# A sandwich layer on eight cores: queries moved earlier, the selection cast on ScalarE, sums in place of means, a longer warm-up

## The chip, the cores and the metric

The kernel runs on the 8 cores of one Trainium2 chip, the same program on each with its own eighth of the rows. No core waits for another. The metric is the device time in microseconds of the slowest core. The engines of a core are TensorE (PE in the profile), VectorE (DVE), ScalarE (ACT), GpSimd (POOL) and SyncE (SP), which issues the DMAs.

## What is computed

Two sequences of 1024 rows by 128 go through causal attention with 16 heads that share one key/value head of width 64 (a null key stands in front), and then through a mixture of 8 experts of which each row takes two, plus a shared expert. Both parts lie between two layernorms and are added to the residual:

```python
def attn(x, Wq, Wkv, null_kv, Wout):
    q = (x @ Wq).reshape(b, n, HEADS, DIM_HEAD).transpose(0, 2, 1, 3) * scale
    kv = concatenate([null_kv, x @ Wkv])                  # keys and values are the same
    sim = where(causal_mask, mask_value, einsum('bhid,bjd->bhij', q, kv))
    return einsum('bhij,bjd->bhid', softmax(sim), kv) ... @ Wout
def ffn(x, ...):
    comb = top-2 of softmax(x @ gate_w.T), scattered over 8 experts
    y = sum over e of comb[:, e] * (silu(x @ w1[e]) * (x @ w3[e])) @ w2[e]
    return y + (silu(x @ sw1) * (x @ sw3)) @ sw2
x = x + _layernorm(attn(_layernorm(x), Wq, Wkv, null_kv, Wout))
x = x + _layernorm(ffn(_layernorm(x), ...))
```

## The kernel before

Each core owns 256 rows (every fourth of its sequence) and computes the keys of all 1024. Five engine programs are written out by hand. Their order is fixed; they meet only at semaphores.

**Start.** SyncE loads the keys' rows in three pieces (`keys_loaded`), then `wide_sb` (identity matrix, key weights, gate weights; `wide_loaded`), query weights, masks, up-projection chunks, the own rows, the output weights and the selection matrix (`sel_raw`, which lies in the space of `heads_out`). TensorE runs `keep_warm(WARM[0])`, 12 matmuls whose result nobody reads, while it waits. VectorE takes row statistics (L1244, L1144), ScalarE the square root (`deviations`, L523), VectorE the reciprocal (L1250) and the normalized tiles (L1265; two of eight on ScalarE, L591). TensorE turns them (L939), ScalarE and VectorE split the turned tokens into a high and a low part (L541, L1149), and TensorE computes keys (L944) and the first queries (L754). In ScalarE's program the cast of the key weights, which waits for `wide_loaded`, stands ahead of the first square root.

**Attention.** The 16 heads go in four quads. A quad has 5 steps (6 in the first and the last). In step `s`, TensorE first makes the scores of step `s + 1` (L816 high part, L820 low part, L823 mask), then up to two uses of a shared PSUM bank, then weighs the values with the probabilities of step `s` (`weigh`, L872), and then the other uses of the step. The uses of quad `q` are written in `FIRST_FILL` (quad 0) and `FILL`. They are 14 "max" units of the next quad (scores for the row maximum, L772 and L775), reduced by VectorE one by one (L1165); "mt", which turns the maxima (L783) so that VectorE can write them as rows (`spread_rows`, L1187), for which the next quad's first low scores wait; "den", the denominators of the quad before (L789), used by `normalize_quad` (L1195 to L1211); and "q", the queries of the quad after next (L754). The high part of the queries is copied by ScalarE (L548), the low part by VectorE (`low_queries`, L1156). All uses share MB = 3 banks in turn, so use `n` waits until VectorE has read use `n - 3`. The first "max" unit of a quad also waits for that quad's low queries. In quad 0 and quad 1 "q" is the last use of the quad, and VectorE works off its uses in the same order.

**Other work of VectorE.** At the head of quad 1, `find_mean` (L1225 a sum, L1226 a multiplication by 1/D) runs for `w_mean` and `x_mean`. Before the first `normalize_quad`, at the end of quad 1, VectorE casts the selection matrix into `sel` (L1308), 40 partitions by 1792; `heads_out` is free only after it.

**Other work of ScalarE.** It computes the exponentials (L638, L645), copies the outputs of a quad (L576), the queries (L548, L554) and the high part of the weights (L559, L569).

**End.** Projection (L920), two norms, the gate, then 23 pieces of the experts with the gate widened over the partitions (`widen`, L1110), and the last norm.

Of the kernel before, what the change touches and what calls it, by code (L numbers as in the profile page):

```python
# [15 lines left out]
P = 128  # L16
# [45 lines left out]
def sandwich_layer(nc, x_own, x_keys, wq, wide_f, wide_b, wout, w_up, sw2, w2, select, out):  # L62
# [17 lines left out]
    E = select.shape[0] - 32  # L80
# [128 lines left out]
    with ExitStack() as ctx:  # L209
# [3 lines left out]
        def sem(name):  # L213
            return ctx.enter_context(nc.semaphore(name))
# [39 lines left out]
        x_mean, x_rest = sb("x_mean", [P, TB, 1]), sb("x_rest", [P, TB, D])  # L254
        x1_rest, x1 = sb("x1_rest", [P, TB, D]), sb("x1", [P, TB, D])
        w_mean, take_mean = sb("w_mean", [P, PAIRS, 1]), sb("take_mean", [P, P])
# [3 lines left out]
        comb_t = sb("comb_t", [32 + E, TOK], F32R)  # L260
        sel = sb("sel", [32 + E, GATES, P], F32R)

        sel_raw = heads_out[:].rearrange("p a n -> p (a n)")[0:32 + E, 0:GATES * P]
# [39 lines left out]
        x1_ready, x1_done = sem("x1_ready"), sem("x1_done")  # L303
        eps_ready, tables_set = sem("eps_ready"), sem("tables_set")
# [76 lines left out]
        LAG = 10  # L381
# [66 lines left out]
        def _(pool):  # L448
# [58 lines left out]
            pool.wait_ge(x1_ready, TB)  # L507
            pool.tensor_tensor(x1[:], x1_rest[:], x_mean[:].broadcast_to([P, TB, D]), ALU.add).then_inc(x1_done, 1)
# [11 lines left out]
        def _(act):  # L520
# [60 lines left out]
            act.wait_ge(wide_loaded, 16)  # L581
            act.activation(wkv_hi[:], wkv_raw, ACT.Copy).then_inc(weights_high, 1)
            act.activation(minus_ident[:, DH:2 * DH], ident[0:DH, 0:DH], ACT.Copy, scale=-1.0).then_inc(minus_ready, 1)
            deviations(1, 0, KB // 2)
            act.wait_ge(wq_loaded, 16)
            act.activation(wq_hi[:, 0:QW], wq_raw[:, 0:QW], ACT.Copy).then_inc(weights_high, 1)

            for h in range(2):
# [4 lines left out]
                if h == 0:  # L593
                    deviations(2, KB // 2, KB // 2)
            act.activation(kf[:, 0:1], null_col[0:DH, :], ACT.Copy, scale=K_SCALE).then_inc(kv_copied, 1)
            act.activation(k_hi[:, 0:1], null_col, ACT.Copy, scale=K_SCALE).then_inc(kv_high, 1)
            for h in range(2):
                high_tokens(1 + h, xk_hi[:, h * CH:(h + 1) * CH], scores[:, 0, h, :])
# [30 lines left out]
            for s, (q, parts) in enumerate(steps):  # L629
# [40 lines left out]
            load_table(2, ACT.Sqrt)  # L670

# [461 lines left out]
        def _(dve):  # L1133
# [89 lines left out]
            def find_mean(mean, src):  # L1223

                link(dve.tensor_reduce(mean, src, AX_X, ALU.add))  # L1225
                link(dve.tensor_scalar(mean, mean, 1.0 / D, None, ALU.mult))  # L1226
# [59 lines left out]
            for q in range(QUADS - 1):  # L1286
                if q == 1:

                    dve.wait_ge(wout_loaded, 16)
                    find_mean(w_mean[:], wout_sb[:])  # L1290
                    dve.wait_ge(own_loaded, 16)
                    find_mean(x_mean[:], x_sb[:])
                for pos in range(start[q + 1] - start[q]):
                    for kind, of, i in fill_of(q).get(pos, []):
                        if kind == "q":
                            low_queries(of)
# [179 lines left out]
```

## Time and profile before

| | us |
|---|---|
| median of two timed runs | 145.08 (144.0 and 146.17) |
| profiled execution, its time | 144.69 |
| its span, slowest core (core 1) | 142.9 |
| spans of the eight cores | 137.2 to 142.9 |

| engine, core 1 | busy us | share | instructions |
|---|---|---|---|
| TensorE matmul | 126.8 | 89% | 815 |
| VectorE | 96.0 | 67% | 221 |
| ScalarE | 79.8 | 56% | 169 |
| GpSimd | 78.0 | 55% | 80 |

The span runs from the first to the last instruction of a core. The time of the execution is 1.8 us more than the span of its slowest core. A matmul's busy time includes its way through the array, so the start-to-start distance says more than the duration.

### The profile page before, as it was taken

The page shows a single profiled execution, that of the slowest core. Times are in us where ns is not written, and L with a number is a line of the kernel's source. Part 1 is how long each engine was busy: PE and PEld are TensorE (multiplying, and loading weights), DVE is VectorE, ACT ScalarE, POOL GpSimd, SP SyncE. Part 2 cuts the span into 40 slices and gives each one's busy share as a digit, 9 for nine tenths or more (in the row PEclk, how much of TensorE's full clock was granted, in tenths as well). Part 3 has the DMA queues.
Part 4 walks back from the last instruction along what each step waited for, and adds up shares of the span by engine and source line. Part 5 has one row for each costly group of instructions (what it writes and reads, how often), then busy time and mean ns, then how long its engine had stood idle before and what let it go on. Part 6 is the DMA issues. An engine that isn't in the chain of part 4 may idle for free.

```text
span 142.9 us, 2359 instructions; the slowest of 8 cores (137.2 to 142.9 us)
## 1 busy us (share of the span) xinstructions
PE 126.8 (89%) x815; PEld 87.9 (62%) x815; DVE 96.0 (67%) x221; ACT 79.8 (56%) x169; POOL 78.0 (55%) x80
## 2 busy tenths in 40 slices
PE   7729999989999399893999899999979999999980
PEld 2116656646666256452366456577849888999960
DVE  6375365776779936799245798366575646799942
ACT  4046766785448053248125923525377677896672
POOL 6032450495998748960067881906940199566900
PEclk9975799999999959999569999999999999999999
DMA  3899993043030400000000000000000000000001
GB/s 81 188 240 263 320 282 114 0 112 110 0 82 33 108 0 0 0 0 0 5 2 0 0 0 0 5 0 0 0 2 5 0 0 0 5 2 0 0 0 37
DMA packets 6429, 7.13 MB, mean 50 GB/s; under 512 B 362, under 2 KB 5546, under 8 KB 6418
## 3 DMA queue, kind: packets, MB, share of 16 engines
q1 hardware_dynamic: 6418, 6.99, 18.2%
q8 instruction: 6, 0.10, 0.3%
q14 instruction: 5, 0.04, 0.1%
HBM read 6.86 MB, written 0.13 MB: 49 GB/s over the span
## 4 chain that ended last, share of the span: by engine, by line
PE 59%; DVE 15%; POOL 8%; issue 6%; ACT 5%; DMA 4%; SPq 1%; POOLq 1%; DVEq 0%
PE misc L772 10%; PE o_ps L872 9%; POOL probs L516 8%; PE scores L1077 6%; PE scores L816 5%; PE scores L820 5%; DMA wide_sb<-wide_f 4%; DVE q_split L1156 3%; PE misc L872 2%; DVE sel L1308 2%; DVE m_part L1165 2%; PE misc L775 2%; PE scores L929 2%; PE misc L1110 2%; PE scores L939 1%
## 5 line engine op out<-in xcount | busy, mean ns | idle before, releaser
L413 POOL TENSOR_TENSOR psums<-psums,probs 128x512 f32<-128x512 f32 (+6 forms) x27 | 29.8, 1105 | 21.4 <-issue 11.6
L1165 DVE TENSOR_REDUCE m_part<-misc 128x1 f32<-128x258 f32 (+5 forms) x56 | 25.6, 497 | 17.9 <-PE misc L775 12.7
L645 ACT ACTIVATE probs<-scores 128x512 f32<-128x512 f32 (+3 forms) x20 | 15.3, 771 | 25.7 <-PE scores L823 19.8
L516 POOL TENSOR_TENSOR probs<-probs,comb_wide 128x256 f32<-128x256 f32 x22 | 17.8, 837 | 12.9 <-ACT comb_wide L715 8.7
L772 PE MATMUL misc<-keys_both,q_split 128*128 128x384 f32 (+10 forms) x56 | 19.6, 410 | 5.1 <-DVE q_split L1156 2.9
L772 PEld LDWEIGHTS misc<-keys_both,q_split 128*128 128x128 f32 (+1 forms) x56 | 11.0, 209 | 11.5 <-issue 4.0
L816 PE MATMUL scores<-q_split,keys_both 128*128 128x512 f32 (+3 forms) x48 | 17.7, 399 | 0.0
L820 PE MATMUL scores<-q_hi,keys_both 128*128 128x512 f32 (+3 forms) x48 | 16.6, 371 | 0.0
L1378 DVE TENSOR_TENSOR q_split<-probs,q_hi 128x256 fp32r<-128x256 f32 (+1 forms) x24 | 14.1, 608 | 3.1 <-ACT q_hi L703 3.0
L461 POOL TENSOR_TENSOR wu_lo<-wu_raw,wu_hi 128x752 fp32r<-128x752 f32 x8 | 14.3, 1790 | 3.0 <-ACT wu_hi L559 3.0
L872 PE MATMUL o_ps<-probs,v_sb 128*64 128x256 f32 (+6 forms) x108 | 13.9, 373 | 0.0
L872 PEld LDWEIGHTS o_ps<-probs,v_sb 128*64 128x64 f32 x108 | 7.1, 142 | 6.8 <-issue 5.2
L1372 DVE TENSOR_TENSOR probs<-xk_sb,scores 128x256 f32<-128x256 f32 (+1 forms) x23 | 9.2, 411 | 2.1 <-ACT xk_sb L692 2.1
L703 ACT ACTIVATE q_hi<-probs 128x256 fp32r<-128x256 f32 (+1 forms) x24 | 9.4, 414 | 1.6 <-POOL probs L516 1.6
L816 PEld LDWEIGHTS scores<-q_split,keys_both 128*128 128x128 f32 x48 | 9.2, 202 | 1.2 <-issue 0.5
L820 PEld LDWEIGHTS scores<-q_hi,keys_both 128*128 128x128 f32 x48 | 9.6, 202 | 0.6 <-issue 0.2
L1077 PE MATMUL scores<-xo_hi,wu_hi 128*128 128x256 f32 (+1 forms) x46 | 9.8, 295 | 0.0
L692 ACT ACTIVATE xk_sb<-scores 128x256 f32<-128x256 f32 (+1 forms) x23 | 8.5, 379 | 1.7 <-PE scores L1077 1.3
L1077 PE MATMUL scores<-xo_lo,wu_hi 128*128 128x256 f32 (+1 forms) x46 | 9.2, 282 | 0.0
L1077 PE MATMUL scores<-xo_hi,wu_lo 128*128 128x256 f32 (+1 forms) x46 | 9.2, 280 | 0.0
L638 ACT ACTIVATE psums<-scores 128x512 f32<-128x512 f32 (+1 forms) x6 | 4.4, 741 | 7.0 <-PE scores L823 3.7
L537 ACT ACT_TABLE_LOAD x6 | 7.7, 1283 | 0.8 <-PEq L1465 0.7
(193 smaller groups left out, 269.7 us busy)
## 6 DMA issues: line engine op xcount, KB each, us to landing
wu_raw<-w_up SPq DMA_DIRECT2D x8, 376.0 KB, 6.3
wout_sb<-wout SPq DMA_DIRECT2D x1, 512.0 KB, 9.5
psums<-wq SPq DMA_DIRECT2D x1, 384.0 KB, 7.3
heads_out<-select SPq DMA_DIRECT2D x1, 280.0 KB
xk_sb<-x_keys SPq DMA_DIRECT2D x2, 128.0 KB, 3.0
xk_sb<-x_keys SPq DMA_DIRECT2D x1, 256.0 KB, 5.4
wide_sb<-wide_f SPq DMA_DIRECT2D x1, 136.5 KB, 5.8
psums<-wq SPq DMA_DIRECT2D x1, 128.0 KB, 5.6
```

The costliest lines, as they stand in the source:

```text
L413: eng.tensor_tensor(acc, acc, probs[:, step_no[s] % NPB, off:off + w], ALU.add).then_inc(summed, 1)
L461: pool.tensor_tensor(wu_lo[:, :, chunk(c)], wu_raw[:, c % NRAW, :, :], wu_hi[:, :, chunk(c)].bitcast(F32), ALU.subtract).then_inc(up_low, 1)
L516: pool.tensor_tensor(hidden[0:rows, i % NH, :], hidden[0:rows, i % NH, :], comb_wide[0:rows, gate, :], ALU.mult).then_inc(scaled, 1)
L645: done = act.activation(probs[:, step_no[s] % NPB, 0:total(parts) - first], step_cols(s)[:, first:total(parts)], ACT.Exp)
L703: act.activation(hidden_hi[0:rows, i % NHS, :], hidden[0:rows, i % NH, :], ACT.Copy).then_inc(hidden_high, 1)
L772: mm = pe.matmul(bank[:, 0:n], q_split[rows, q % QB, g * P:(g + 1) * P], k_hi[rows, c0:c0 + n], start=True, stop=True)
L816: pe.matmul(dst, k_hi[:, kb * P:(kb + 1) * P], q_split[:, q % QB, cols], start=first, stop=False, skip_group_check=True)
L820: mm = pe.matmul(dst, k_lo[:, kb * P:(kb + 1) * P], q_hi[:, par, cols], start=False, stop=True, skip_group_check=True)
L872: mm = pe.matmul(bank[odd * DH:(odd + 1) * DH, dst], v_sb[:, kb, :], parity_of(src, odd), start=kb == 0 and (t0 == 0 or q == QUADS - 1), s ...
L1077: mm = pe.matmul(up_bank(i)[0:rows, m, :], weights[:, m, c0:c0 + rows], tokens[:], start=m == 0 and weights is wu_hi and tokens is xo_hi, ...
L1165: dve.tensor_reduce(m_part[:, g, slot:slot + 1], misc[:, use_no["max", q, i] % MB, 0:n], AX_X, ALU.max).then_inc(unit_max, 1)
L1378: dve.tensor_tensor(hidden_lo[0:rows, i % NHS, :], hidden[0:rows, i % NH, :], hidden_hi[0:rows, i % NHS, :].bitcast(F32), ALU.subtract).th ...
```

## The change

Queries: in quad 0, "q" goes from the last step (position 5) to the end of position 3; in the other quads from the end of position 3 to the end of position 1. ScalarE copies their high part in the step after. VectorE makes their low part two uses later than TensorE's order has it. The selection matrix is cast by ScalarE in step 5 (the last of quad 0), and its low half starts at row 64, so it has 72 partitions and the DMA brings 72 rows. `find_mean` is gone: VectorE takes only the sums, subtracts sum/D with one `scalar_tensor_tensor`, and ScalarE forms `x_mean` near the end. The warm-up has 24 matmuls. In ScalarE's start the first square root stands ahead of the wait for `wide_loaded`, the query weights come after the second square root, and the first cast of turned tokens stands ahead of the null key.

```diff
-    FIRST_FILL = {1: ["max"] * 3, 2: ["max"] * 5, 3: ["max"] * 5, 4: ["max"] * 1, 5: ["mt", "q"]}
-    WARM = (12, 3, 1, 8, 3, 1)
-    FILL = {0: ["max"] * 4, 1: ["max"] * 5, 2: ["max"] * 5, 3: ["mt", "den", "q"], 4: []}
+    FIRST_FILL = {1: ["max"] * 3, 2: ["max"] * 5, 3: ["max"] * 5 + ["q"], 4: ["max"] * 1, 5: ["mt"]}
+    WARM = (24, 3, 1, 8, 3, 1)
+    FILL = {0: ["max"] * 4, 1: ["max"] * 5 + ["q"], 2: ["max"] * 5, 3: ["mt", "den"], 4: []}
...
-        comb_t = sb("comb_t", [32 + E, TOK], F32R)
-        sel = sb("sel", [32 + E, GATES, P], F32R)
+        comb_t = sb("comb_t", [DH + E, TOK], F32R)
+        sel = sb("sel", [DH + E, GATES, P], F32R)
...
-        LAG = 10
+        LAG, SEL_AT, LOW_LATER = 10, 5, 2
...
             pool.wait_ge(x1_ready, TB)
+            pool.wait_ge(mean_ready, 1)
...
-            act.wait_ge(wide_loaded, 16)
-            act.activation(wkv_hi[:], wkv_raw, ACT.Copy).then_inc(weights_high, 1)
-            act.activation(minus_ident[:, DH:2 * DH], ...)
-            deviations(1, 0, KB // 2)
-            act.wait_ge(wq_loaded, 16)
-            act.activation(wq_hi[:, 0:QW], wq_raw[:, 0:QW], ACT.Copy).then_inc(weights_high, 1)
...
+            deviations(1, 0, KB // 2)
+            act.wait_ge(wide_loaded, 16)
+            act.activation(wkv_hi[:], wkv_raw, ACT.Copy).then_inc(weights_high, 1)
+            act.activation(minus_ident[:, DH:2 * DH], ...)
+            normalized(0)
+            deviations(2, KB // 2, KB // 2)
+            act.wait_ge(wq_loaded, 16)
+            act.activation(wq_hi[:, 0:QW], wq_raw[:, 0:QW], ACT.Copy).then_inc(weights_high, 1)
+            normalized(1)
+            high_tokens(1, xk_hi[:, 0:CH], scores[:, 0, 0, :])
             act.activation(kf[:, 0:1], ...)
             act.activation(k_hi[:, 0:1], ...)
-            for h in range(2):
-                high_tokens(1 + h, xk_hi[:, h * CH:(h + 1) * CH], scores[:, 0, h, :])
+            high_tokens(2, xk_hi[:, CH:], scores[:, 0, 1, :])
...
-                ahead = pos == start[q + 1] - start[q] - 1
-                due = fill_of(q).get(pos, [])[:None if ahead else 2] + fill_of(q).get(pos - 1, [])[2:]
-                for kind, of, _ in due:
+                for kind, of, _ in fill_of(q).get(pos - 1, []):
                     if kind == "q":
                         high_queries(of)
+                if s == SEL_AT:
+                    act.wait_ge(sel_loaded, 16)
+                    act.activation(sel[:].rearrange("e g n -> e (g n)"), sel_raw, ACT.Copy).then_inc(sel_ready, 1)
...
             load_table(2, ACT.Sqrt)
+            act.wait_ge(x_summed, 1)
+            act.activation(x_mean[:], x_sum[:], ACT.Copy, scale=1.0 / D).then_inc(mean_ready, 1)
...
-            def without_mean(dst, src, mean, rows):
-                return dve.tensor_tensor(dst, src, mean.broadcast_to([P, rows, D]), ALU.subtract)
+            def without_mean(dst, src, total, rows):
+                return dve.scalar_tensor_tensor(out=dst, in0=total.broadcast_to([P, rows, D]), scalar=-1.0 / D, in1=src,
+                                                op0=ALU.mult, op1=ALU.add)
...
-                    find_mean(w_mean[:], wout_sb[:])
+                    link(dve.tensor_reduce(w_sum[:], wout_sb[:], AX_X, ALU.add))
                     dve.wait_ge(own_loaded, 16)
-                    find_mean(x_mean[:], x_sb[:])
+                    dve.tensor_reduce(x_sum[:], x_sb[:], AX_X, ALU.add).then_inc(x_summed, 1)
+                    dve.wait_ge(x_summed, 1)
+                work = [use for pos, made in sorted(fill_of(q).items()) for use in made]
+                for use in [use for use in work if use[0] == "q"]:
+                    at = work.index(use)
+                    work.insert(at + LOW_LATER, work.pop(at))
...
-                            if of == 0:
-                                dve.wait_ge(sel_loaded, 16)
-                                dve.tensor_copy(sel[:].rearrange("e g n -> e (g n)"), sel_raw).then_inc(sel_ready, 1)
```

## Rows read from the trace of the kernel before

**Rows 1.** Spans and granted TensorE clock by core.

```profile
core 1: 142.9 us, clock 0.938
core 2: 137.2 us, clock 0.973
core 3: 139.9 us, clock 0.958
```

**Rows 2.** Chain that ended last, core 1: start us, us, what.

```profile
43.82 1.23 DVE w_mean L1225
45.07 1.05 DVE w_mean L1226
...
46.60 2.06 DVE x_mean L1226
...
61.07 2.93 DVE sel L1308
...
66.54 0.69 DVE q_split L1156
```

**Rows 3.** TensorE's waits, timeline of core 1: start, us, instruction, [idle before <-releaser].

```profile
49.03 0.39 PE L772 MATMUL misc<-keys_both,q_split 128*128 128x256 f32 x1 [2.17 <-DVE m_part L1165]
...
59.32 0.39 PE L783 MATMUL misc<-wide_sb,m_all 128*8 128x128 f32 x2 [0.55 <-DVE m_all L1173]
...
68.00 0.47 PE L772 MATMUL misc<-keys_both,q_split 128*128 128x130 f32 x1 [2.27 <-DVE q_split L1156]
```

**Rows 4.** The same timeline of core 3.

```profile
67.75 0.33 PE L772 MATMUL misc<-keys_both,q_split 128*128 128x130 f32 x1 [2.27 <-DVE q_split L1156]
...
69.66 0.36 PE L772 MATMUL misc<-keys_both,q_split 128*128 128x256 f32 x1
...
78.40 0.39 PE L783 MATMUL misc<-wide_sb,m_all 128*8 128x128 f32 x2 [0.54 <-DVE m_all L1173]
```

**Rows 5.** Timeline of core 2: the warm-up, the cast, TensorE's restart behind it.

```profile
0.98 5.30 PE L929 MATMUL misc<-key_scale 128*128 128x512 bf16 x12 [0.98 <-POOL eps_sb L450]
...
59.87 1.18 DVE L1308 CAST sel<-heads_out 40x1792 fp32r<-40x1792 f32 x1
...
65.05 0.33 PE L772 MATMUL misc<-keys_both,q_split 128*128 128x130 f32 x1 [0.52 <-DVE q_split L1156]
```

**Rows 6.** Stretches of core 1: window, length, TensorE busy, granted clock, DMA.

```profile
10.00:13.00 3.00, 3.00 (x11) 0.50 1.02 296
...
50.00:52.00 2.00, 2.00 (x10) 0.54 0.00 0
...
70.00:72.00 2.00, 2.00 (x8) 0.50 0.00 0
...
114.00:120.00 6.00, 6.00 (x38) 1.00 0.00 0
```

**Rows 7.** The start on core 1, timeline.

```profile
0.98 5.11 PE L929 MATMUL misc<-key_scale 128*128 128x512 bf16 x12 [0.98 <-POOL eps_sb L450]
...
7.13 0.87 DVE L1244 BATCH_NORM_STATS2 stats<-xk_sb 128x6 f32<-128x128 f32 x4 [1.44 <-DMA xk_sb<-x_keys]
8.02 0.31 ACT L582 ACTIVATE wkv_hi<-wide_sb 128x128 fp32r<-128x128 f32 x1 [5.78 <-DMA wide_sb<-wide_f]
...
8.70 0.18 DVE L1250 RECIPROCAL rstd<-std 128x4 f32<-128x4 f32 x1 [0.69 <-ACT std L523]
...
10.00 2.12 PE L939 MATMUL scores<-wide_sb,xn 128*128 128x128 f32 x8 [3.91 <-DVE xn L1265]
...
16.75 0.33 PE L772 MATMUL misc<-keys_both,q_split 64*128 64x130 f32 x1
```

**Rows 8.** The end of quad 0 on core 1, timeline of TensorE and VectorE.

```profile
40.42 0.39 PE L783 MATMUL misc<-wide_sb,m_all 128*8 128x128 f32 x2
...
40.84 1.29 DVE L1187 TENSOR_TENSOR q_hi<-misc,wide_sb 8x512 fp32r<-8x512 f32 x2 [0.48 <-PE misc L783]
```

**Rows 9.** ScalarE's instructions grouped by line and shape, core 1.

```profile
L645 ACT ACTIVATE probs<-scores 128x1024 f32<-128x1024 f32 x8 | 8.2, 1027 | 16.6 <-PE scores L823 15.5 <-PE scores L820 1.2
```

More of the change, by code:

```diff
@@ L592, in _ @@
                                    scale=rstd[:, t:t + 1]).then_inc(norm_act, 1)
[L593 to L594 removed]
+            deviations(1, 0, KB // 2)
+            act.wait_ge(wide_loaded, 16)
+            act.activation(wkv_hi[:], wkv_raw, ACT.Copy).then_inc(weights_high, 1)
+            act.activation(minus_ident[:, DH:2 * DH], ident[0:DH, 0:DH], ACT.Copy, scale=-1.0).then_inc(minus_ready, 1)
+            normalized(0)
[4 more added lines that the diff above has]
+            high_tokens(1, xk_hi[:, 0:CH], scores[:, 0, 0, :])
             act.activation(kf[:, 0:1], null_col[0:DH, :], ACT.Copy, scale=K_SCALE).then_inc(kv_copied, 1)
             act.activation(k_hi[:, 0:1], null_col, ACT.Copy, scale=K_SCALE).then_inc(kv_high, 1)
[L597 to L598 removed]
+            high_tokens(2, xk_hi[:, CH:], scores[:, 0, 1, :])
             act.wait_ge(wq_rest_loaded, 16)
@@ L1289, in _ @@
                     dve.wait_ge(wout_loaded, 16)
-                    find_mean(w_mean[:], wout_sb[:])
+                    link(dve.tensor_reduce(w_sum[:], wout_sb[:], AX_X, ALU.add))
                     dve.wait_ge(own_loaded, 16)
-                    find_mean(x_mean[:], x_sb[:])
[L1293 to L1296, printed above, removed]
-                        elif kind == "max":
-                            maxima(of, i)
-                            if i == U - 1:
-                                whole_maxima(of)
-                        elif kind == "mt":
-                            for half in range(2):
-                                spread_rows(of, half)
-                        elif kind == "den":
-                            if of == 0:
-                                dve.wait_ge(sel_loaded, 16)
-                                dve.tensor_copy(sel[:].rearrange("e g n -> e (g n)"), sel_raw).then_inc(sel_ready, 1)
-                            normalize_quad(of)
+                    dve.tensor_reduce(x_sum[:], x_sb[:], AX_X, ALU.add).then_inc(x_summed, 1)
[4 more added lines that the diff above has]
+                    work.insert(at + LOW_LATER, work.pop(at))
+                for kind, of, i in work:
+                    if kind == "q":
+                        low_queries(of)
+                    elif kind == "max":
+                        maxima(of, i)
+                        if i == U - 1:
+                            whole_maxima(of)
+                    elif kind == "mt":
+                        for half in range(2):
+                            spread_rows(of, half)
+                    elif kind == "den":
+                        normalize_quad(of)
             def reciprocals(n, done, end):
@@ L1418 @@
     patterns = gate_patterns(E, HID)
-    select = np.zeros((32 + E, len(patterns), P), np.float32)
+    DH = np.asarray(L0_attn_null_kv).shape[0]
+    select = np.zeros((DH + E, len(patterns), P), np.float32)
     for g, owner in enumerate(patterns):
-        for half in (0, 32):
+        for half in (0, DH):
             select[half + owner, g, np.arange(P)] = 1
@@ L1431 @@
     null = np.asarray(L0_attn_null_kv)
-    DH = null.shape[0]
     spans_f, spans_b = wide_parts(P, DH, E, KB, QH, GQ)
```

20 lines of the change are left out of this document (9 added, 11 removed).

## The prediction

> **What bounds the kernel now.** I read the spans by core first. They differ by 5.7 us though all cores run the same program, and the longer the span, the lower the mean granted clock [rows 1]. So time is lost to TensorE's clock, and not equally. The chain of waits says that TensorE carries the kernel. From 28 us on it leaves TensorE for long only twice, at 43.8 and at 61.1 [rows 2]. TensorE's timeline shows these as its long waits in the quads, 2.17 and 2.27 us [rows 3]. The first stands behind the two means on VectorE, the second behind the cast of the selection and the queries of quad 3. The windows show the second cost: after each wait the granted clock is at 1.2 GHz for some microseconds [rows 6]. From the start of the second stretch on core 1 (68.00) to its end are 74.9 us; on core 3, where the clock stayed at full after the same wait, 139.9 - 67.75 = 72.15 [rows 1, 3, 4]. So this fall cost 2.7 us, over about 6 us at the lower level, some 0.45 us for each. The first fall I price the same way: from the fourth "max" unit of quad 1 to L783 core 1 takes 59.32 - 49.03 = 10.29 us, core 3 takes 78.40 - 69.66 = 8.74 for the same work in quad 2 [rows 3, 4]: 1.55 us. Core 2 shows what the cast alone does: there it took 1.18 us instead of 2.93, TensorE waited 0.52 instead of 2.27, and the rest took 137.2 - 65.05 = 72.15 [rows 1, 2, 5]. At the start the same thing stands: TensorE ends its 12 warm-up matmuls at 6.1, is idle for 3.91 us, and then turns tokens and computes keys at 1.2 GHz [rows 6, 7].
>
> **The start.** ScalarE now takes the first square root when the statistics are there, not behind the load of `wide_sb` that releases it at 8.02. VectorE's next obstacle is its own third load of keys, whose statistics end at 8.00. So the reciprocal comes at 8.02 instead of 8.70: 0.68 us [rows 7]. Moving the null key behind the first token cast gives another 0.1 to 0.2; I take 0.1. Moving the query weights behind the second square root costs nothing: the turning of the tokens hides them and their low part on GpSimd; without that cover it would take back at most what the square root gave. The turned tokens are wanted from 9.3 us. The warm-up must be over by then. Its 12 matmuls took 5.11 us, 0.43 apart, which is 512 columns at 1.2 GHz [rows 7]. If the clock rises near 6 us, 24 of them are over at 0.98 + 12 x 0.43 + 12 x 0.22 = 8.8; if it never rises, at 11.3. I take the first, because core 1's twelve took 5.11 us and core 2's 5.30 [rows 5, 7], so on core 1 the last ones already ran faster. TensorE then has no idle time and keeps 2.4 GHz. From the first turned tile to L772 at 16.75 it streams 8 tiles of 128 columns at about 0.27 each, six matmuls of 512 and six of 256 [rows 7]: 4608 columns of L944 and L754, 3.84 us at 1.2 GHz, 1.92 at 2.4. Two of the 512s lie partly beside ScalarE's second token cast. I count 1.5 us there and 0.3 for the tiles. Sum 0.68 + 0.1 + 1.5 + 0.3 = 2.6 us. Bounds: 0.7 (only the square root) and 3.0. Everything behind follows, since nothing in the quads waits for a load.
>
> **The means.** The two multiplications go, 1.05 + 2.06 us of VectorE. The two sums stay, 1.23 + 0.43 [rows 2]. VectorE is back at the maxima 3.1 us earlier, more than TensorE's wait of 2.17 [rows 3], so the wait and the low clock behind it go: 2.17 + 1.55 = 3.72 us. The subtraction in the form of one instruction is of 128x1024 and 128x256 as before, in a place where VectorE waits anyway. The multiplication for `x_mean` on ScalarE falls in its idle time before the projection's result, after a table load; its reader on GpSimd comes two norms later.
>
> **The cast.** 2.93 us leave VectorE. On ScalarE it is one pass of 1792 elements: between 1.03 us (the row for 1024) and 1.80 (that row scaled) [rows 9]. I take 1.75, nearer the scaled end, since only a small fixed part of an instruction doesn't grow with its columns. The Trainium skill, in "ScalarE: Activation LUTs", puts an ACTIVATE with immediate scale at 186 ns + 0.833 ns per element, which would be 1.68; for 1024 it gives 1.04, and the trace agrees with 1.03. Queued behind it are the exponentials of quad 1's first step. L783 comes at 40.42 [rows 8] plus 0.97 for the queries ahead of it, 41.4, and ScalarE ends quad 0's exponentials near 42. So the cast ends near 43.7 and the new exponentials near 44.7. TensorE goes from 41.4 through scores (2.0 us with the wait below), `weigh` 0.8, scores 1.3 and two units 0.4, and wants them at 45.9. The cast is hidden with 1.2 us to spare, which is also what VectorE's 2.93 in place of 1.75 would use up. The 72 rows come in a burst of loads that is over long before step 5. The loads behind them on SyncE's queue (up-projection and down-projection weights) slip a little and are wanted later than they land; a slip of under 1 us is all that 32 more rows can make by the rate of 260 to 300 GB/s [rows 6]. The widening matmuls have the same columns, so nothing changes there.
>
> **The queries.** Their TensorE work moves and doesn't shrink. At the end of quad 0 it covered the wait for the maxima's rows. Without it, the low scores of quad 1 wait for `spread_rows`, 1.29 us in two halves that start 0.42 after L783 [rows 8]. TensorE has two high matmuls of 512 columns (0.46 us) for this time. The second half ends 1.73 after L783, and I get 0.66 us of new net wait. Quad 0 also gets a short wait of 0.35 where "q" needs a bank whose maximum VectorE has not yet read. In quad 1 the queries are filled 0.9 us after they start. ScalarE's copies end at 2.15, VectorE first takes two maxima of 512 columns, which are filled near 2.4 and 2.6, until 3.5, and then the two low parts of 0.7 each [rows 2] until 4.95. TensorE does scores, two units and `weigh` until 3.75, then needs the queries' bank: 1.2 us of new wait, between 0 (if `weigh` or the scores run longer) and 2.2. The bank of "q" costs 0.1. Against this, quad 3's first unit at 68.00 no longer waits: the cast is gone and the low queries were done in quad 1. VectorE's denominators still wait for ScalarE's copy of quad 1's outputs, but TensorE has two units and 1 us of `weigh` to do meanwhile. So 2.27 us and the low clock behind it go [rows 3].
>
> **The sum**, on core 1: 142.9 - 2.6 - 3.72 - 2.27 - 2.7 + 0.66 + 0.35 + 1.2 + 0.1 = 133.9 us. Core 3, with no second fall, gives 139.9 - 2.6 - 3.72 - 2.27 + 2.31 = 133.6. I expect the cores to lie closer together. Around the span lie 1.8 us (144.69 - 142.9), which gives 135.7 against 144.69. The runs' median of 145.08 is 0.4 above the profiled execution, so I say 136.0.
>
> **Rivals.**
> 1. *A new wait takes the clock as well.* The wait for the low queries in quad 1 comes out near 2.2 us, and the clock falls behind it as behind the old ones [rows 3, 6]. For it: the path over ScalarE and VectorE has five steps in a row. Against it: waits of 0.55 took nothing, nor did the 0.52 of core 2 [rows 3, 5], and mine is half of 2.2. Price 1.0 + 1.55: 138.5.
> 2. *The warm-up is in the way.* If the clock rises late, 24 matmuls at 0.43 end at 11.3, 2 us after the tiles are wanted. The start then gains about nothing: 136.0 + 2.6 = 138.6. Against it: the end of the 12 on core 1 [rows 7].
> 3. *The waits only change their name.* ScalarE or the 3 banks hold TensorE in both quads for about as long, and the falls of the clock stay. Only the start and a little of the waits is gained, 145.1 - 2.6 = 142.5 or more. Against it: VectorE loses 6 us of work in the two places, which is more than both waits [rows 2, 3].
> 4. *Slower: the denser stream loses the clock.* With TensorE busy nearly all the time on all cores, a die could be granted less than full speed. At 0.45 us for each us at 1.2 GHz, the gain of 9 us is used up after 20 us at the lower level in the quads or the experts, and 2% slower is reached after 27; 30 us there give 149.5. Against it: in the experts all engines of all cores are already dense, and the granted clock is 1.00 [rows 6]. The Trainium skill, "TensorE: Matmul & The Clock Gate", in Part 1, says that a die drops to 13/16 of the clock once three of its cores run dense matmuls. By that rule some 100 us of matmuls would take 16/13 of their time, and the kernel would need about 159 us. No row here shows such a level, before the change or in its densest part.
>
> **Chances and range.** Forecast 0.66 (134.0 to 137.5), rival 1 0.14, rival 2 0.10, rival 3 0.07, rival 4 0.03. The range of 133.8 to 139.5 reaches from the forecast with no new wait in quad 1 and the full start gain to just above the first two rivals. A measurement of this kernel tells about 2% from no change, 142.2 to 148.0. Faster by more: the forecast and rivals 1 and 2, 0.90; within: rival 3, 0.07; slower: rival 4, 0.03.
>
> **What would show it.** Right: no TensorE wait over 1.5 us between 28 and 90 us; the granted clock at 1.00 from about 7 us to the end on every core; L772's first unit near 14 us instead of 16.75; spans within 2 us of each other; a wait of about 1.2 us in quad 1 released by L1156, and one of about 0.7 at the first scores of quad 1 released by L1187. Wrong: a window at 0.50 after 10 us, a first turned tile later than 10 us, or TensorE waiting on ScalarE's exponentials behind the cast.

## The result and the profile after

| | before | after |
|---|---|---|
| median of the timed runs | 145.23 (10 runs, 143.92 to 151.9) | 137.8 (11 runs, 136.71 to 140.68) |
| ratio | | 0.950 (95% interval 0.944 to 0.955) |
| profiled execution, its time | 144.69 | 136.96 |
| span of its slowest core | 142.9 (core 1) | 135.0 (core 5) |

The kernel is 5% faster. 136.0 was predicted, 1.8 us too little; 137.8 lies in the full range of 133.8 to 139.5, but 0.3 us above the range of the forecast itself, 134.0 to 137.5. Medians here are over all runs of a kernel, ratios over the undisturbed ones only, so the two need not agree to the last tenth. In the changed kernel every line number is 6 higher where this text compares them (L778 was L772).

The spans of the changed kernel by core, with the granted clock [rows 1]:

```profile
core 1: 133.8 us, clock 0.978
core 2: 131.9 us, clock 0.991
...
core 5: 135.0 us, clock 0.978
core 6: 131.6 us, clock 0.995
core 7: 134.5 us, clock 0.987
```

TensorE's timeline of its core 1 (start, us, instruction, [idle before <-releaser]), with all its waits over 0.2 us up to 60 us [rows 3, 7]:

```profile
0.97 7.32 PE L935 MATMUL misc<-key_scale 128*128 128x512 bf16 x24 [0.97 <-POOL eps_sb L451]
8.89 0.89 PE L945 MATMUL scores<-wide_sb,xn 128*128 128x128 f32 x4 [0.59 <-DVE xn L1267]
10.41 0.85 PE L945 MATMUL scores<-wide_sb,xn 128*128 128x128 f32 x4 [0.63 <-DVE xn L1267]
...
14.44 0.33 PE L778 MATMUL misc<-keys_both,q_split 64*128 64x130 f32 x1
...
28.69 0.33 PE L778 MATMUL misc<-keys_both,q_split 128*128 128x130 f32 x1 [0.65 <-DVE q_split L1162]
...
36.34 0.99 PE L760 MATMUL misc<-early 128*128 128x256 f32 x6 [0.25 <-DVE m_part L1171]
...
40.58 0.47 PE L826 MATMUL scores<-q_hi,keys_both 128*128 128x512 f32 x1 [0.21 <-DVE q_hi L1193]
...
54.57 0.73 PE L778 MATMUL misc<-keys_both,q_split 128*128 128x384 f32 x3 [1.43 <-DVE q_split L1162]
56.67 0.59 PE L789 MATMUL misc<-wide_sb,m_all 128*8 128x128 f32 x2 [0.55 <-DVE m_all L1179]
```

The waits of 2.17 and 2.27 us are gone. The warm-up ends 0.59 us before the first turned tile, where 3.91 us were idle, and L778 stands at 14.44, not at 16.75 [rows 7]. A new wait of 1.43 us stands at 54.57. Behind 60 us no wait is over 0.9 us. The windows of the same core (window, length, TensorE busy, granted clock, DMA) show what that wait did [rows 6]:

```profile
10.00:13.00 3.00, 2.48 (x12) 1.00 1.01 251
...
56.00:60.00 4.00, 3.45 (x16) 0.57 0.00 0
```

and the same windows of core 2, where the wait is as long:

```profile
10.00:13.00 3.00, 3.00 (x16) 1.00 1.11 295
...
56.00:60.00 4.00, 3.91 (x23) 1.00 0.00 0
```

The clock fell behind this wait on cores 1, 3, 4 and 5, and stayed on 0, 2, 6 and 7. The length of the idle time alone does not decide it: in the kernel before, the clock fell behind the wait of 2.17 us on all eight cores, but behind the later one, 2.26 to 2.29 us on seven cores, on cores 0, 1 and 5 only.

To see where the time went I cut the cores into stages, start to start, from TensorE's timelines. The stages are: T, the first 128x130 unit of 128 partitions (28.69 on core 1); the end of quad 0 (L783, after: L789), of quad 1, of quad 2; the experts' first matmul (L1077, after: L1083); the first of the down-projection; the end.

| us | before | after |
|---|---|---|
| T, slowest core and core 1 | 31.0, 31.0 | 30.7, 28.7 |
| T to the end of quad 0 | 9.41 | 10.63 |
| quad 1 | 18.90 | 17.36 |
| quad 2 | 17.56 / 19.32 / 22.06 (cores 2 / 3 / 1) | 16.11, with a fall of the clock 17.5 to 17.8 |
| then to the experts' first matmul | 25.5 | 25.5 |
| experts up to the first down-projection | 11.48 | 9.45 to 9.55 |
| the rest | 24.5 | 24.6 to 24.7 |
| T to the end | 107.3 to 111.9 | 103.7 to 105.5 |

### The profile page after: what moved, and what is told of

It reads as the page before. It is cut to its first block, busy times and chain, and to the rows that moved or that the text cites. A ratio compares the mean times of both kernels' runs of the same rounds, so it can differ in the third digit from the quotient of the medians.

```text
span 135.0 us, 2383 instructions; the slowest of 8 cores (131.6 to 135.0 us)
## 1 busy us (share of the span) xinstructions
PE 123.3 (91%) x827; PEld 84.8 (63%) x827; DVE 90.8 (67%) x218; ACT 81.2 (60%) x171; POOL 78.8 (58%) x80
## 4 chain that ended last, share of the span: by engine, by line
PE 61%; POOL 11%; DVE 10%; issue 6%; DMA 4%; ACT 4%; POOLq 1%; SPq 1%; DVEq 0%
POOL probs L518 11%; PE o_ps L878 10%; PE misc L778 9%; PE scores L822 7%; PE scores L826 6%; DMA xk_sb<-x_keys 4%; PE scores L1083 3%; DVE m_part L1171 3%; PE misc L795 3%; PE misc L878 2%; PE misc L760 2%; PE misc L781 2%; PE scores L935 2%; DVE q_split L1162 2%; PE scores L829 2%
## 5 line engine op out<-in xcount | busy, mean ns | idle before, releaser
L518 POOL TENSOR_TENSOR probs<-probs,comb_wide 128x256 f32<-128x256 f32 x22 | 18.5, 874 | 10.5 <-ACT comb_wide L721 8.4
L778 PE MATMUL misc<-keys_both,q_split 128*128 128x384 f32 (+10 forms) x56 | 18.1, 385 | 2.1 <-DVE q_split L1162 2.1
L822 PE MATMUL scores<-q_split,keys_both 128*128 128x512 f32 (+3 forms) x48 | 17.2, 389 | 0.0
L826 PE MATMUL scores<-q_hi,keys_both 128*128 128x512 f32 (+3 forms) x48 | 16.0, 359 | 0.2 <-DVE q_hi L1193 0.2
L462 POOL TENSOR_TENSOR wu_lo<-wu_raw,wu_hi 128x752 fp32r<-128x752 f32 x8 | 14.3, 1791 | 3.0 <-ACT wu_hi L561 3.0
L1381 DVE TENSOR_TENSOR q_split<-probs,q_hi 128x256 fp32r<-128x256 f32 (+1 forms) x24 | 14.9, 642 | 1.2 <-ACT q_hi L709 1.2
L778 PEld LDWEIGHTS misc<-keys_both,q_split 128*128 128x128 f32 (+1 forms) x56 | 10.1, 193 | 7.5 <-issue 3.0
L1083 PE MATMUL scores<-xo_hi,wu_hi 128*128 128x256 f32 (+1 forms) x46 | 9.7, 291 | 0.5 <-DVE probs L1375 0.5
L826 PEld LDWEIGHTS scores<-q_hi,keys_both 128*128 128x128 f32 x48 | 9.1, 191 | 1.2 <-issue 0.9
L935 PE MATMUL misc<-key_scale 128*128 128x512 bf16 x27 | 8.8, 496 | 1.0 <-POOL eps_sb L451 1.0
L1083 PE MATMUL scores<-xo_lo,wu_hi 128*128 128x256 f32 (+1 forms) x46 | 9.1, 279 | 0.0
L1083 PE MATMUL scores<-xo_hi,wu_lo 128*128 128x256 f32 (+1 forms) x46 | 9.1, 279 | 0.0
```

Of the source, the lines that this page charges most:

```text
L462: pool.tensor_tensor(wu_lo[:, :, chunk(c)], wu_raw[:, c % NRAW, :, :], wu_hi[:, :, chunk(c)].bitcast(F32), ALU.subtract).then_inc(up_low, 1)
L518: pool.tensor_tensor(hidden[0:rows, i % NH, :], hidden[0:rows, i % NH, :], comb_wide[0:rows, gate, :], ALU.mult).then_inc(scaled, 1)
L778: mm = pe.matmul(bank[:, 0:n], q_split[rows, q % QB, g * P:(g + 1) * P], k_hi[rows, c0:c0 + n], start=True, stop=True)
L822: pe.matmul(dst, k_hi[:, kb * P:(kb + 1) * P], q_split[:, q % QB, cols], start=first, stop=False, skip_group_check=True)
L826: mm = pe.matmul(dst, k_lo[:, kb * P:(kb + 1) * P], q_hi[:, par, cols], start=False, stop=True, skip_group_check=True)
L935: pe.matmul(bank.rearrange("p (j n) -> p j n", j=CH // P), some, some.unsqueeze(1).broadcast_to([P, CH // P, P]), start=True, stop=True, s ...
```

## Experiments

Each is an edit of the changed kernel, if nothing else is said. The times of the changed kernel beside them are those above.

### The queries in their old places

```diff
-    FIRST_FILL = {... 3: ["max"] * 5 + ["q"], 4: ["max"] * 1, 5: ["mt"]}
-    FILL = {..., 1: ["max"] * 5 + ["q"], ..., 3: ["mt", "den"], 4: []}
-    LAG, SEL_AT, LOW_LATER = 10, 5, 2
+    FIRST_FILL = {... 3: ["max"] * 5, 4: ["max"] * 1, 5: ["mt", "q"]}
+    FILL = {..., 1: ["max"] * 5, ..., 3: ["mt", "den", "q"], 4: []}
+    LAG, SEL_AT, LOW_LATER = 10, 5, 0
...
```

ScalarE's copies of the high part go back to their old steps too.

> The changed kernel with the queries back in the last uses of quads 0 and 1, and their low part in TensorE's order. Theory A (the gain in the quads comes from the work taken off VectorE; the place of the queries is worth little, and its new wait costs what it saves): the wait of 1.43 us in quad 1 is gone, a wait of about 0.8 us stands at the first unit of quad 3 instead, no fall of the clock in most cores, and the time is 0 to 1.5 us below the changed kernel's 137.8. Theory B (the move is what removed the second wait): TensorE waits about 2 us before quad 3's first unit, the clock falls behind it in some cores, and the time is 139.5 to 141.

135.73 us, ratio 0.936 (0.930 to 0.943). T to the end is 102.1 to 102.3 us on every core, no wait behind the queries, no fall of the clock in the quads. One wait is new; TensorE's timeline of its core 1:

```profile
43.49 1.08 PE L880 MATMUL o_ps<-psums,v_sb 128*64 128x512 f32 x4 [0.83 <-ACT o_sb L578]
```

It is a wait for ScalarE's copy of quad 0's outputs, which stands behind the cast (the expectation of the last run calls them quad 1's). Even with it the old places are better, by 1.6 us on a core whose clock stayed and by 3.3 on one where it fell. Moving the queries was a loss.

### The low queries not postponed

```diff
-    LAG, SEL_AT, LOW_LATER = 10, 5, 2
+    LAG, SEL_AT, LOW_LATER = 10, 5, 0
```

> The changed kernel with the low queries in TensorE's order (LOW_LATER 0), that is two maxima earlier. Theory A (the 1.43 us wait in quad 1 is VectorE's two maxima of 0.58 us ahead of the low queries, and the fall of the clock at 56 us comes from this wait): wait below 0.3 us, granted clock 1.00 from 50 to 62 us on all cores, a new wait of about 0.4 us at L789 in quad 0, time 1 to 2.5 us below 137.8. Theory B (the wait is set by the path over ScalarE): it shrinks by less than 0.5 us and the time stays within 0.5 us.

136.91 us, ratio 0.943 (0.939 to 0.947). The interval overlaps that of the changed kernel, so the traces decide. The wait of 1.43 and the fall behind it are gone. The waits that came in its place, on core 1:

```profile
39.27 0.39 PE L789 MATMUL misc<-wide_sb,m_all 128*8 128x128 f32 x2 [0.73 <-DVE m_all L1179]
...
55.13 0.38 PE L789 MATMUL misc<-wide_sb,m_all 128*8 128x128 f32 x2 [0.29 <-DVE m_all L1179]
```

T to the end is 103.1 us. So the wait comes from the postponing of two uses, and taking that away saves 0.6 us and the fall. With the old places it was 102.2, so the early queries cost 0.9 us even without the postponing.

### Five idle matmuls inside the new wait

```diff
                     weigh(s)
+                if q == 1 and pos == 2:
+                    keep_warm(5, scores[:, s % 2, 1, :])
```

> The changed kernel with five warm-up matmuls of 512 columns (1.1 us) in the 1.43 us wait of quad 1, so the wait stays as long but TensorE is not idle in it. Theory A (the fall of the clock at 56 us in half of the cores is a price of this wait): no window under 1.00 between 50 and 62 us, from the fifth matmul to the end of the span every core takes what the cores without a fall take (about 103.8 us from quad 1's first unit), slowest core 1 to 1.7 us faster. Theory B (the fall comes with the work behind it, or with the 0.55 us wait): it stays in about half of the cores and the time stays at 137.8.

Core 1, as before for these rows:

```profile
53.89 1.25 PE L935 MATMUL scores<-key_scale 128*128 128x512 bf16 x5
...
55.38 0.74 PE L778 MATMUL misc<-keys_both,q_split 128*128 128x384 f32 x3 [0.24 <-DVE q_split L1164]
```

The clock stays at 1.00 from 56 to 60 us on every core, and T to the end is 103.8 on every core. So the fall came from the idle time, and costs 1.4 to 1.7 us where it comes (quad 2 takes 17.5 to 17.8 us with it, 16.11 without). But the median, 137.95 us, didn't move: in this run the clock fell on five cores between 10 and 17 us, and their T of up to 32.1 set the end. Removing the fall at 56 us gained nothing in this run, as the start decided which core was last.

### The start: 12 warm-up matmuls; ScalarE's old order

```diff
-    WARM = (24, 3, 1, 8, 3, 1)
+    WARM = (12, 3, 1, 8, 3, 1)
```

> The changed kernel with 12 warm-up matmuls. Theory A (the longer warm-up keeps the clock up through the tokens and keys): TensorE idles about 3 us ahead of the first turned tile, windows at 0.50 between 9 and 15 us on most cores, the first L778 near 16 us instead of 14.4 on core 1, time 1.5 to 2 us above 137.8. Theory B (the start is set by loads and VectorE, so the warm-up's length changes nothing): within 0.5 us of 137.8.

139.24 us, ratio 0.949 (0.944 to 0.954), an interval that holds the changed kernel's own ratio: inconclusive as a time. The windows of its slowest core, core 1, show the mechanism, the clock low where core 1 of the changed kernel has 1.00:

```profile
7.00:10.00 3.00, 0.39 (x2) 0.53 0.97 234
10.00:13.00 3.00, 2.63 (x11) 0.50 1.04 274
13.00:16.00 3.00, 3.00 (x11) 0.50 1.01 198
```

All cores agree on this. In the three profiled kernels with 12 warm-up matmuls (the kernel before, its edit further down and this run) the clock fell between 7 and 19 us on all eight cores; in the ten with 24, on one to five of eight. But the slowest core gained nothing by it: its first unit for the row maximum (L772 in the kernel before, L778 in the changed one) came at 16.75, 16.80 and 17.80 us with 12, and at 16.44 to 18.14 us with 24.

The other run of the start has ScalarE wait for `wide_sb` ahead of the first square root again, and puts the query weights and the null key back:

```diff
-            deviations(1, 0, KB // 2)
             act.wait_ge(wide_loaded, 16)
             ...
+            deviations(1, 0, KB // 2)
+            act.wait_ge(wq_loaded, 16)
```

> The changed kernel with ScalarE's start in the order of before (key weights, square root, query weights, first normalized tile; null key ahead of the token casts). Theory A (the first square root no longer waits for wide_sb): the reciprocal L1252 comes about 0.7 us later on cores where wide_sb lands after the statistics, the whole kernel 0.3 to 1 us later. Theory B (loads of keys and VectorE's statistics set the start, the square root is not late): no difference beyond 0.3 us.

137.92 us, that of the changed kernel. The order does what it was made for: here the reciprocal starts 0.2 to 0.9 us after the third statistics end, and in the changed kernel as they end. But it has no effect on the time that these runs can tell, as the first units of L778 lie between 13.29 and 16.44 us on the cores of one execution of the changed kernel.

### The multiplications back on VectorE

```diff
-                    link(dve.tensor_reduce(w_sum[:], wout_sb[:], AX_X, ALU.add))
+                    find_mean(w_sum[:], wout_sb[:])
...
-                    dve.tensor_reduce(x_sum[:], x_sb[:], AX_X, ALU.add).then_inc(x_summed, 1)
+                    find_mean(x_mean[:], x_sb[:])
...
```

The subtraction takes its old form again, and ScalarE no longer forms `x_mean`.

> The changed kernel with the two multiplications by 1/D back on VectorE. Theory A (this work was the first wait): TensorE waits about 2 us at the fourth unit of quad 1 (L778, released by L1171), the two TENSOR_SCALAR take about 1 and 2 us again although their tiles have 8 and 2 columns, the clock falls behind the wait, and from quad 1's first unit to the end it takes 107 to 107.6 us where the change takes 103.8 without a fall; time about 3.5 us above 137.8. Theory B (another use fills the gap): under 1 us.

138.02 us, and 103.8 us from T to the end where the clock stayed, as in the changed kernel: no cost that shows. My theory fell. VectorE's timeline of its core 1:

```profile
45.84 0.17 DVE L1229 TENSOR_SCALAR w_sum<-w_sum 128x8 f32<-128x8 f32 x1
46.05 0.42 DVE L1228 TENSOR_REDUCE x_mean<-x_sb 128x2 f32<-128x256 f32 x1
46.51 0.17 DVE L1229 TENSOR_SCALAR x_mean<-x_mean 128x2 f32<-128x2 f32 x1
```

The same two instructions took 1.05 and 2.06 us before [rows 2]. What differs is GpSimd. Here it ends L462 at 45.84, just when the first multiplication starts, and begins its next instruction at 47.45, as the exponentials that it adds come later from ScalarE, behind the cast. Its timeline in the kernel before, core 1:

```profile
44.30 1.78 POOL L461 TENSOR_TENSOR wu_lo<-wu_raw,wu_hi 128x752 fp32r<-128x752 f32 x1
46.55 2.60 POOL L413 TENSOR_TENSOR psums<-psums,probs 128x896 f32<-128x896 f32 x2 [0.48 <-ACT probs L645]
```

Its L461 ends at 46.08, VectorE's first multiplication at 45.07 + 1.05 = 46.12. The first of the two L413 took 2.07 us by the view of the tile and ended at 48.62, VectorE's second multiplication at 46.60 + 2.06 = 48.66. Each ended when the GpSimd instruction that had begun before it ended. That asked for a test of its own.

### The kernel before, with the multiplications cut into other pieces

An edit of the kernel before, not of the changed one:

```diff
-                link(dve.tensor_scalar(mean, mean, 1.0 / D, None, ALU.mult))
+                n = mean.shape[1]
+                for c0, c1 in ((0, n - 1), (n - 1, n)):
+                    link(dve.tensor_scalar(mean[:, c0:c1], mean[:, c0:c1], 1.0 / D, None, ALU.mult))
```

> The kernel before with the two multiplications by 1/D cut into odd numbers of columns: 7 and 1 for w_mean, 1 and 1 for x_mean. The arithmetic is the same, in four instructions and not two. Then each of the four takes 0.1 to 0.3 us though GpSimd works beside them as before, VectorE is back at the maxima about 2.2 us earlier, the first wait of TensorE in quad 1 (2.17) and the low clock behind it go, and the kernel takes 1.5 to 3.7 us less than before: about 142. Theory B: any instruction of VectorE waits there for GpSimd. Then the four take 3 us or more together, the wait stays or grows, and the time is that of before or up to 2 us longer.

137.71 us, ratio 0.950 (0.943 to 0.958): this cut alone gives as much as the whole change. Its timeline of core 1 (VectorE, GpSimd), and the view of the two tiles (ns min/median/max):

```profile
45.12 1.23 DVE L1228 TENSOR_SCALAR w_mean<-w_mean 128x7 f32<-128x7 f32 x2
46.38 0.42 DVE L1225 TENSOR_REDUCE x_mean<-x_sb 128x2 f32<-128x256 f32 x1
46.84 0.34 DVE L1228 TENSOR_SCALAR x_mean<-x_mean 128x1 f32<-128x1 f32 x2
```

```profile
44.35 1.78 POOL L461 TENSOR_TENSOR wu_lo<-wu_raw,wu_hi 128x752 fp32r<-128x752 f32 x1
46.59 2.63 POOL L413 TENSOR_TENSOR psums<-psums,probs 128x896 f32<-128x896 f32 x2 [0.47 <-ACT probs L645]
```

```profile
L1228 DVE TENSOR_SCALAR w_mean<-w_mean x2: 154/596/1037, 45.1 to 46.2; 128x7 f32<-128x7 f32 x1, 128x1 f32<-128x1 f32 x1
...
L1228 DVE TENSOR_SCALAR x_mean<-x_mean x2: 153/154/154, 46.8 to 47.0; 128x1 f32<-128x1 f32 x2
```

GpSimd works as before. The three single columns took 0.15 us each, the last two of them in the middle of its L413. The 7 columns still took 1.04 us, to the end of L461 at 46.13. So theory A holds in that not every instruction waits, and fell in its "odd": the single column escapes, 7 columns don't. The Trainium skill, "SBUF — State Buffer", in "Who interferes with whom", says that a VectorE instruction in a two-port mode and a GpSimd instruction exclude each other, that the one issued first keeps the shared ports for the whole instruction, and that a TENSOR_SCALAR can enter such a mode; the ends at 46.12 and 48.66 agree with it.

Both waits shrank, by TensorE's timeline of this core:

```profile
47.56 0.39 PE L772 MATMUL misc<-keys_both,q_split 128*128 128x256 f32 x1 [0.67 <-DVE m_part L1165]
...
63.57 0.33 PE L772 MATMUL misc<-keys_both,q_split 128*128 128x130 f32 x1 [0.86 <-DVE q_split L1156]
```

The second one shrank though the cast was not touched: it took 1.52 us in place of 2.93 [rows 2], as it now came at another moment of GpSimd's work. The windows 48 to 50 and 64 to 66 us are at 1.00, so both falls are gone, and T to the end is 104.6 to 104.7 us on all cores, against 107.3 to 111.9.

### The cast back on VectorE, with early and with late queries

```diff
-                if s == SEL_AT:
-                    act.wait_ge(sel_loaded, 16)
-                    act.activation(sel..., sel_raw, ACT.Copy).then_inc(sel_ready, 1)
...
+                        if of == 0:
+                            dve.wait_ge(sel_loaded, 16)
+                            dve.tensor_copy(sel..., sel_raw).then_inc(sel_ready, 1)
```

The first run has this edit alone:

> The changed kernel with the cast of the selection back on VectorE ahead of the first normalize_quad (72 partitions), queries early. Theory A (cast and late queries together made the second wait; with the queries early, TensorE has units and weigh to do while VectorE casts): a wait of 0.3 to 0.8 us at the fourth unit of quad 2, no fall of the clock from it, time at most 0.8 us above 137.8. Theory B (the cast alone makes the wait): a wait of about 2 us with a fall of the clock in some cores, 2 us or more above 137.8.

137.51 us, as the changed kernel. The cast took 2.50 us on core 1 and up to 2.75 on the others, and nothing in quad 2 waits for it. The second run has it together with the queries in their old places:

> The kernel q_late (queries in their old places) with the cast back on VectorE as well: of the change only the means, the warm-up and the start are left. Theory A (cast on VectorE and late queries together make the second wait, and each of the two edits alone removes it): the wait of about 2.3 us before quad 3's first unit is back, behind it the clock falls in some cores, and the time is 2 to 4 us above q_late's 135.7. Theory B (the cast costs nothing in itself): within 0.8 us of q_late.

135.19 us (134.91 to 135.91), as fast as the cast on ScalarE with late queries (135.73). My theory fell again. VectorE's and TensorE's timeline of its core 1:

```profile
56.47 1.61 DVE L1313 CAST sel<-heads_out 72x1792 fp32r<-72x1792 f32 x1
```

```profile
62.09 0.33 PE L777 MATMUL misc<-keys_both,q_split 128*128 128x130 f32 x1 [0.95 <-DVE q_split L1161]
```

In quad 1 nothing waits, though the cast is not on ScalarE and GpSimd works at the time of the old multiplications as it did before: quad 1 takes 14.96 us against 18.90. So the first wait had two remedies, and either alone is enough: taking the multiplications away (this run), or, as the timeline of the run with the multiplications back shows it, delaying GpSimd's additions by the cast on ScalarE.

For the cast, I had counted the 2.93 us of before as work. Here the cast came first, and it was GpSimd that waited; its timeline of this core:

```profile
57.22 1.00 POOL L489 TENSOR_TENSOR psums<-psums,probs_edge 8x32 f32<-8x32 f32 x1
58.17 1.78 POOL L462 TENSOR_TENSOR wu_lo<-wu_raw,wu_hi 128x752 fp32r<-128x752 f32 x1
```

L489 takes 0.26 us where nothing is beside it; here it took 1.00. That costs nothing, as nobody waits for GpSimd there.

### The low gates at row 32 again, with 40 and with 72 rows

```diff
-        comb_t = sb("comb_t", [DH + E, TOK], F32R)
-        sel = sb("sel", [DH + E, GATES, P], F32R)
+        comb_t = sb("comb_t", [32 + E, TOK], F32R)
+        sel = sb("sel", [32 + E, GATES, P], F32R)
...
-                    dve.tensor_tensor(comb_t[DH:DH + E, :], ...)
+                    dve.tensor_tensor(comb_t[32:32 + E, :], ...)
...
```

> The changed kernel with the low gates back at row 32: selection and gates of 40 rows, so the 14 widening matmuls contract over 40 partitions; nothing else is touched. Theory A: the experts' first part (first matmul of the up-projection to first of the down-projection) was shortened from 11.48 to 9.5 us by the row 64 alone. Then it is 11.5 us again, the pieces with a widening pair follow each other at 1.33 us and not at 0.96, and the kernel takes about 2 us longer than the changed one: 139.8 us. Theory B: the gain came from something that the change did earlier (GpSimd, ScalarE or loads are further ahead when the experts begin). Then this part stays at 9.5 us and the time at 137.8.

The second run has the low half at row 32 too, but keeps the 72 rows:

> The changed kernel with the low gates at row 32, but selection and gates still have 72 rows (rows 40 to 71 are zero), so the widening matmuls still contract over 72 partitions. If what matters is over how many rows the matmul runs (40 fits in the first half of the array, 72 doesn't), the experts' first part takes 9.5 us, as in the changed kernel, and the time is 137.8. If what matters is where the low half lies (in the same half of the partitions as the high one, when VectorE and ScalarE write it and TensorE reads it), it takes 11.5 us and the time is about 139.8.

With 40 rows 138.91 us, ratio 0.959 (0.950 to 0.967); with 72 rows 136.95, ratio 0.944 (0.939 to 0.950). Both intervals touch that of the changed kernel, so the stages are the better measure. The widening matmuls of 40 rows on core 1:

```profile
106.08 0.50 PE L1116 MATMUL misc<-comb_t,sel 40*128 40x256 f32 x2
107.41 0.50 PE L1116 MATMUL misc<-comb_t,sel 40*128 40x256 f32 x2
```

and of 72 rows with the low half at 32:

```profile
104.63 0.40 PE L1116 MATMUL misc<-comb_t,sel 72*128 72x256 f32 x2
105.56 0.40 PE L1116 MATMUL misc<-comb_t,sel 72*128 72x256 f32 x2
```

A piece with a widening pair takes 1.33 us with 40 rows and 0.93 with 72. The experts' first part takes 11.3 to 11.4 us against 9.45 to 9.56, and 0.2 us of that is given back in the down-projection. What counts is over how many partitions the matmul runs, not where the low half lies. By T to the end on cores without a fall of the clock, 105.4 against 103.8, the 72 rows are worth 1.6 us. Why a matmul over 40 rows is dearer there, no run shows.

### A version from the parts

Late queries (as in the first experiment, here left out of the edit), the cast in step 7, 30 warm-up matmuls and 2 behind the fourth turned tile:

```diff
-    WARM = (24, 3, 1, 8, 3, 1)
+    WARM = (30, 3, 1, 8, 3, 1)
-    LAG, SEL_AT, LOW_LATER = 10, 5, 2
+    LAG, SEL_AT, LOW_LATER = 10, 7, 0
...
+                if t == KB // 2 - 1:
+                    keep_warm(2, misc[:, MB - 1, :])
```

> The changed kernel with the queries back in their old places (their low part not postponed), the cast of the selection on ScalarE two steps later (step 7, in quad 1), 30 warm-up matmuls, and two more after the fourth turned tile. Expected from the parts: the queries in their old places gave 135.7 us, with a wait of 0.84 us behind ScalarE's copy of quad 1's outputs, which stood behind the cast; in step 7 the cast lies in a time when ScalarE waits, so this goes: 134.9. If the warm-up now bridges the time to the turned tokens on the slowest core too (there the clock fell between 11 and 15 us), another 0.5 to 1: about 134. If the longer warm-up stands in the way of the tokens on the cores whose loads come early, it is 135.5 or more.

Its six runs took 132.35, 133.0 and four times 135.12 to 135.78 us, median 135.29; 134 was expected. All six are faster than every run of either kernel. The ratio of 0.915 (0.906 to 0.924) goes by the first two alone. In the other four, one to three cores had a mean clock of 0.965 to 0.967, and no trace shows where they lost it; by their times this version is no faster than late queries with the cast on VectorE (135.19). The profiled run is the one of 132.35 us. Its spans by core:

```profile
core 3: 129.3 us, clock 0.991
...
core 7: 130.6 us, clock 0.997
```

All eight lie within 1.3 us. T is 27.9 to 29.3, T to the end 101.2 to 101.4 on all cores, and no wait in the quads is over 0.65 us. In this run the clock stayed at 1.00 from 7 to 120 us on every core.

## Why the prediction came out as it did

**The forecast held in its direction and nearly in its size** (137.8 against 136.0, inside the full range), but two of its terms were wrong and offset each other on core 1, whose span of 133.8 looks like the predicted 133.9. That agreement is luck.

**The start** was right for the core on which it was worked out. Core 1 reached L778 at 14.44, 2.31 us earlier; 2.6 was the term. The granted clock was 1.00 between 7 and 10 us on every core, so rival 2 didn't come. What was missed is that the slowest core has no such gain. The slowest T went from 31.0 to 30.7 only: on cores 0 and 7 the warm-up ended before the tokens came and the clock fell between 11 and 15 us. In ten profiled kernels with 24 warm-up matmuls the slowest core is never clearly earlier than with 12; only the version with 30 and 2 has all first units by 15.07. Of the two parts of the term, the earlier square root has no effect that the runs can tell.

**The means.** The term of 3.72 us was right in size: wait and fall went. Its two parts held too: with the multiplications cut in the kernel before, quad 1 takes 3.07 us less, of which 1.50 are the wait (2.17 to 0.67) and 1.57 the fall, for which 1.55 had been set down. From T to the end of quad 1 the steps of the prediction give 28.31 - 3.72 + 0.97 (queries) + 0.66 + 0.35 + 1.2 + 0.1 = 27.87; it took 27.99. Its reason failed. The prediction took 1.05 + 2.06 us as VectorE's work. They were 0.17 each and the rest waiting for GpSimd, as the same instructions beside an idle GpSimd and the single columns showed. And in the changed kernel the removal was not even needed, as no wait came with the multiplications back on VectorE.

**The cast.** The 1.68 us on ScalarE and their cover were right: L664 stood at 39.89, the exponentials behind it at 41.63. From quad 1's end to quad 2's the steps give 19.32 - 2.27 - 0.97 = 16.08, and 16.11 were measured. But the move wasn't needed for it: the second wait falls to 0.86 with the cut multiplications alone.

**The queries.** The wait in quad 1 came where it was put, released by L1162, 1.43 us against 1.2. The step that failed is the one that set it apart from the old waits: "waits of 0.55 took nothing ... and mine is half of 2.2". On four cores of eight 1.43 us took the clock, so rival 1's mechanism came at two thirds of its wait. It cost 1.4 to 1.7 us of quad 2 on these cores, one of them the slowest. And what the prediction booked as +0.66 + 0.35 + 1.2 + 0.1 bought nothing: the 2.27 us it was set against goes without it.

**The widening.** "The widening matmuls have the same columns, so nothing changes there" is the other step that failed. The experts' first part became 1.9 to 2.0 us shorter, with 0.2 lost again behind it.

**The sum again**, on core 1: 142.9 - 2.3 (start) - 3.7 - 2.3 - 2.7 + 2.4 (queries and waits up to the end of quad 1) - 1.8 (widening) + 1.4 (fall behind the new wait) = 133.9. The slowest core was another one, core 5, with a T 0.8 later and the fall: 135.0. The rest to 137.8 is 2.0 around the span and 0.8 from the profiled execution to the median.

**The signs to look for.** Right: no wait over 1.5 us between 28 and 90, L778 near 14 (on core 1; 13.29 to 16.44 over all), the wait by L1162, ScalarE's exponentials in time. Wrong: the clock at 1.00 everywhere and spans within 2 us (3.4). One of the signs named for being wrong came, windows at the low clock after 10 us. The wait before the low scores of quad 1 shows as 0.21 and not 0.7, but that is only its first part: from L789 to the weighing of the values behind it the changed kernel takes 2.20 us, and the run with late queries and the cast on VectorE 2.29 with 0.98 of queries in it, so 0.89 us were lost there against the 0.66 of the prediction. The bank of "q" cost 0.25 against 0.35. Rival 3 had nothing, rival 4 neither: between 68 and 120 us the clock is at 1.00, outside the last microseconds only 1.2 and 2.4 GHz are seen.

What stays open: the 0.8 us from the profiled execution to the median, why some cores lose the clock behind 1.43 us, or behind 2.27, and others don't, and where four runs of the last version lost 2 to 3 us.

## What to carry to other kernels

A duration that is far too long for its size, such as 2 us for two columns, may be a wait; look at what the neighbouring engine does when it ends before a part of the kernel is moved to another engine. Test the parts of a change one by one: here one of them lost 1.6 us or more, another did nothing that the times can tell, and two were remedies for the same wait. And with clocks that differ by core, a gain counts only on the core that ends last, so first bring the cores together.

## What was not expected

- A single column of a TENSOR_SCALAR took 0.15 us in the middle of a GpSimd instruction, 2 columns took 2.06 us and 7 columns 1.04, to the end of the GpSimd instruction that was running.
- The blocking goes both ways: behind VectorE's cast an 8x32 addition of GpSimd took 1.00 us in place of 0.26.
- Matmuls of 256 columns over 40 partitions between ones over 128 are dearer than over 72: 1.33 against 0.93 us for a piece with two of them.
- Idle time of 1.43 us was followed by the fall of the clock to 1.2 GHz on four cores of eight, and idle time of 2.26 to 2.29 us in the kernel before on only three of seven, while 2.17 us took it on all eight.
